# A two-layer recurrent mixing kernel: full-height rank matmuls, the variance in PSUM, and a new order of the steps on all engines

## The edit

The stack and w2 get 128 rows in place of 98; rows 98 to 127 of the stack are set to 1.0 once and those of w2 to 0, so they add nothing. The group norm's variance plus epsilon is kept in a free quarter of the PSUM bank bank_n instead of SBUF. All plans have new ticks, and so a new order. The plans of ScalarE, VectorE and the DMA queue are cut here to what the text speaks of.

```diff
-        w2 = sb("w2", [RANK2_ROWS, RANK2_COLS], F32R)
+        w2 = sb("w2", [P, RANK2_COLS], F32R)
...
-        v_eps = sb("v_eps", [P, P])
...
+        v_eps = bank_n[:, 2 * P:3 * P]
...
                 mm(in_bank_a[f"{MIX_NAMES[f]}{h}"][:, :], w2[:, (2 * f + h) * P:(2 * f + h + 1) * P],
-                   t_stack[0:RANK2_ROWS, f, :])\
+                   t_stack[:, f, :])\
                     .then_inc(a_m, 1)
...
             plan_pe = (
-                (872, a_transpose, 0), (874, a_transpose, 1), (987, a_rank1, 0), (1046, a_rank1, 1),
-                (1224, a_rank2_w, 0), (1333, a_rank2_w, 1), (1353, a_rank2_k, 0), (1366, a_rank2_k, 1),
-                (1595, a_decay1), (1727, a_rank2_v, 0), (1756, a_rank2_v, 1), (1791, a_decay2, 0),
-                (1849, a_decay2, 1), (1868, a_proj_k, 0), (1873, a_proj_k, 1), (1905, a_rank2_r, 0),
-                (1922, a_rank2_r, 1), (1960, a_proj_v, 0), (2134, a_proj_v, 1), (2217, a_rank2_g, 0),
-                (2291, a_rank2_g, 1), (2420, a_proj_r, 0), (2423, a_proj_r, 1), (2554, a_proj_g, 0),
-                (2604, a_proj_g, 1), (2619, a_headsum, 0), (2632, a_headsum, 1), (3927, c_center, 0),
-                (4261, c_center, 1), (4627, c_variance), (4958, c_rstd_spread, 0), (5124, c_rstd_spread, 1),
-                (5222, c_out_proj, 0), (5223, c_out_proj, 1), (5368, c_transpose, 0), (5448, c_transpose, 1),
-                (5491, c_ffn_key, 0), (5504, c_ffn_key, 1), (5543, c_ffn_gate, 0), (5663, c_ffn_gate, 1),
-                (5687, c_ffn_value, 0), (5713, c_ffn_value, 1),
-                *at(b_reduce, 2825, 3217, 3753, 3910),
+                (820, a_transpose, 0), (873, a_transpose, 1), (930, a_rank1, 0), (1014, a_rank1, 1),
+                (1248, a_rank2_w, 0), (1274, a_rank2_w, 1), (1359, a_rank2_k, 0), (1366, a_rank2_k, 1),
+                (1405, a_decay1), (1547, a_rank2_v, 0), (1592, a_rank2_v, 1), (1765, a_decay2, 0),
+                (1872, a_decay2, 1), (1945, a_proj_k, 0), (1967, a_proj_k, 1), (1994, a_rank2_r, 0),
+                (1999, a_rank2_r, 1), (2084, a_proj_v, 0), (2116, a_proj_v, 1), (2218, a_rank2_g, 0),
+                (2276, a_rank2_g, 1), (2328, a_proj_r, 0), (2352, a_proj_r, 1), (2391, a_proj_g, 0),
+                (2541, a_proj_g, 1), (2571, a_headsum, 0), (2619, a_headsum, 1), (3979, c_center, 0),
+                (4225, c_center, 1), (4402, c_variance), (4952, c_rstd_spread, 0), (5107, c_rstd_spread, 1),
+                (5175, c_out_proj, 0), (5194, c_out_proj, 1), (5335, c_transpose, 0), (5372, c_transpose, 1),
+                (5461, c_ffn_key, 0), (5562, c_ffn_key, 1), (5639, c_ffn_gate, 0), (5674, c_ffn_gate, 1),
+                (5724, c_ffn_value, 0), (5750, c_ffn_value, 1),
+                *at(b_reduce, 3092, 3110, 3720, 3930),
             )
...
             plan_act = (
-                (60, a_sums), (450, a_squares), (912, a_norm), (1011, a_shift_row), (1018, a_affine, 0),
...
+                (94, a_sums), (427, a_squares), (692, a_norm), (877, a_shift_row), (881, a_affine, 0),
...
             def rank2_hi(n, c):
                 act.wait_ge(raw0_loaded, 16)
-                act.copy(w2[:, :], raw_w2[0]).then_inc(w2_hi, 1)
+                act.wait_ge(w2_zero, 1)
+                act.copy(w2[0:RANK2_ROWS, :], raw_w2[0]).then_inc(w2_hi, 1)
...
-            opening_act = ((578, decay2_hi), (851, rank2_hi), (973, rank2_l1_hi),)
+            opening_act = ((150, rank2_hi), (290, decay2_hi), (1130, rank2_l1_hi),)
...
             plan_pool = (
-                (816, a_rstd_), (1064, a_before, 0), (1120, a_before, 1), (2092, a_mix_add, MW, 0),
-                (2155, a_mix_add, MW, 1), (2157, a_mix_add, MK, 0), (2168, a_mix_add, MK, 1),
-                (2170, a_mix_add, MV, 0), (2260, a_mix_add, MV, 1), (2300, a_mix_add, MR, 0),
-                (2385, a_mix_add, MR, 1), (2419, a_mix_add, MG, 0), (2482, a_mix_add, MG, 1), (2669, a_ruk_, 0),
-                (2691, a_ruk_, 1), (5437, c_keep_), (5520, c_rstd_), (5643, c_key_add, 0), (5644, c_key_add, 1),
-                (5654, c_gate_add, 0), (5686, c_gate_add, 1), (5708, c_square_relu, 0), (5740, c_square_relu, 1),
-                *at(b_product, 2685, 2688, 2778, 2800, 3229, 3389, 3443, 3446, 3600, 3637, 3721, 3778, 3852, 3924, 3961, 4056),
+                (955, a_rstd_), (1181, a_before, 0), (1183, a_before, 1), (1781, a_mix_add, MW, 0),
+                (2007, a_mix_add, MW, 1), (2262, a_mix_add, MK, 0), (2299, a_mix_add, MK, 1),
+                (2310, a_mix_add, MV, 0), (2384, a_mix_add, MV, 1), (2465, a_mix_add, MR, 0),
+                (2545, a_mix_add, MR, 1), (2612, a_mix_add, MG, 0), (2616, a_mix_add, MG, 1), (2666, a_ruk_, 0),
+                (2696, a_ruk_, 1), (5520, c_rstd_), (5545, c_keep_), (5614, c_key_add, 0), (5630, c_key_add, 1),
+                (5642, c_gate_add, 0), (5704, c_square_relu, 0), (5706, c_gate_add, 1), (5711, c_square_relu, 1),
+                *at(b_product, 2700, 2710, 2794, 2991, 3102, 3247, 3606, 3707, 3788, 3864, 3888, 3911, 4059, 4071, 4079, 4090),
             )
...
-            pool.memset(t_stack[0:RANK2_ROWS, :, :].bitcast(F32), 1.0).then_inc(ones_ready, 1)
+            pool.memset(t_stack[:, :, :].bitcast(F32), 1.0).then_inc(ones_ready, 1)
...
-            opening_dve = ((14, decay2_lo), (606, rank2_lo), (927, rank2_l1_lo),)
+            opening_dve = ((0, decay2_lo), (257, rank2_lo), (733, rank2_l1_lo),)
+            dve.memset(w2[96:P, :].bitcast(F32), 0.0).then_inc(w2_zero, 1)
```

More of the change, by code:

```diff
@@ L207, in build @@
         w2_hi, w2_ready, w2_kept, init_done = map(sem, ("w2_hi", "w2_ready", "w2_kept", "init_done"))
-        pow_ready, ones_ready = sem("pow_ready"), sem("ones_ready")
+        pow_ready, ones_ready, w2_zero = sem("pow_ready"), sem("ones_ready"), sem("w2_zero")
         raw_wd_loaded, wd_hi, wd_ready, wd_kept = map(sem, ("raw_wd_loaded", "wd_hi", "wd_ready", "wd_kept"))
@@ L410, in switch_rest @@
                     sp.dma_start(wa[:, REST_A:PROJ_A], weights_a[1, :, REST_A:PROJ_A]).then_inc(wa_loaded, 16)
-                    sp.dma_start(words(w2[:, :]), rank2_l1).then_inc(wa_loaded, 16)
+                    sp.dma_start(words(w2[0:RANK2_ROWS, :]), rank2_l1).then_inc(wa_loaded, 16)
                     sp.dma_start(words(wd[:, :]), decay2_l1).then_inc(wa_loaded, 16)
@@ L488, in _ @@
             plan_sp = (
[L489 to L493, removed]
+                (1267, next_x), (2697, next_t, 0), (2801, next_t, 1), (3026, switch_front), (3160, next_g),
+                (3178, front_valid), (3418, keep_v, 0), (3680, next_states), (3729, switch_rest), (3982, keep_v, 1),
+                (4035, rest_valid), (4246, switch_proj), (4462, proj_valid), (4996, next_row_c), (5295, switch_norm),
+                (5317, norm_valid), (6167, next_residual), (6367, switch_ffn), (6474, ffn_valid), (7171, store),
+                *at(widen_v, 3726, 3544, 3727, 3672, 3733, 3864, 3901, 4006, 4097, 4122, 4219, 4168, 4220, 4240, 4380, 4561),
             )
@@ L986, in _ @@
             plan_act = (
-                (60, a_sums), (450, a_squares), (912, a_norm), (1011, a_shift_row), (1018, a_affine, 0),
[L988 to L1000, removed]
+                (94, a_sums), (427, a_squares), (692, a_norm), (877, a_shift_row), (881, a_affine, 0),
+                (895, a_affine, 1), (1234, a_tanh, 0), (1243, a_ranks_hi, 0), (1299, a_tanh, 1),
@@ new lines, in _ @@
+                (1325, a_ranks_hi, 1), (1816, a_decay_tanh), (1840, a_decay_hi), (1974, a_decay_exp, 0),
+                (2005, a_decay_exp, 1), (2116, a_keys, 0), (2120, a_keys, 1), (2189, a_values, 0),
+                (2295, a_values, 1), (2333, b_keys, 0), (2363, a_bonus_weights), (2502, b_decay, 0),
+                (2540, a_receptances, 0), (2546, a_receptances, 1), (2776, a_gate, 0), (2818, a_gate, 1),
+                (2837, b_keys, 1), (2926, b_decay, 1), (4249, c_centred, 0), (4324, c_squares, 0),
@@ new lines, in _ @@
+                (4362, c_centred, 1), (4409, c_shift_row), (4611, c_squares, 1), (4725, c_var_eps),
+                (4726, c_root_sq, 0), (4804, c_root_sq, 1), (4947, c_root_sq, 2), (5244, c_sums, 0),
+                (5303, c_sq_sums, 0), (5340, c_sums, 1), (5367, c_sq_sums, 1), (5550, c_norm), (5567, c_affine, 0),
+                (5622, c_key_parts, 0), (5638, c_affine, 1), (5646, c_key_parts, 1), (5671, c_gate_parts, 0),
+                (5703, c_relu_, 0), (5705, c_gate_parts, 1), (5730, c_relu_, 1), (5739, c_sigmoid, 0),
@@ L1001, in _ @@
+                (5740, c_sigmoid, 1),
+                *at(b_init, 2512, 2636, 2659, 2668, 2717, 2800, 2808, 2854, 3041, 3109, 3268, 3397, 3652, 3729, 3733, 3833),
             )
@@ L1260, in _ @@
             plan_dve = (
[L1261 to L1271, removed]
@@ L1272, in _ @@
-                *at(b_scan, 2522, 2524, 2525, 2610, 2628, 2655, 2684, 2720, 2827, 2829, 3149, 3462, 3529, 3602, 3783, 3790),
+                (1037, a_xx_, 0), (1117, a_xx_, 1), (1195, a_ranks_lo, 0), (1223, a_ranks_lo, 1),
```

(11 more changed lines are left out.)

## The program it belongs to

```python
xa = _ln(x, ln1_w, ln1_b)
sx = concatenate([state[:, i0 + 1][:, None], xa[:, :-1]], axis=1) - xa
t = tanh((xa + sx * maa_x) @ maa_w1).reshape(B, L, 5, -1)
m = einsum('blfd,fdc->blfc', t, maa_w2)            # rank 32, five mixes w k v r g
xw = xa + sx * (maa_w + mw)                         # and xk, xv, xr, xg alike
w = exp(-exp(time_decay + tanh(xw @ decay_w1) @ decay_w2))
r, k, v, g = xr @ Wr.T, xk @ Wk.T, xv @ Wv.T, silu(xg @ Wg.T)
def step(s, inp):                                   # scan over the tokens
    a = k_l[..., :, None] * v_l[..., None, :]
    out = einsum('bhs,bhst->bht', r_l, faaaa * a + s)
    return a + w_l[..., None] * s, out
y = ((y - gm) * rsqrt(gv + EPS)) * gn_w + gn_b      # group norm by head
x = x + y * g @ Wo.T
xc = _ln(x, ln2_w, ln2_b)
sxc = concatenate([state[:, i0][:, None], xc[:, :-1]], axis=1) - xc
rr = sigmoid((xc + sxc * fmaa_r) @ fWr.T)
kk = square(relu((xc + sxc * fmaa_k) @ fWk.T))
x = x + rr * (kk @ fWv.T)
```

## Baseline

| | before |
|---|---|
| time, median of 3 runs | 1009.34 us (1009.33 to 1011.03) |
| profiled execution | 1009.64 us, span 1007.8 us |
| PE busy | 837.8 us (83%) |
| DVE busy | 803.0 us (80%) |
| POOL busy | 744.9 us (74%) |
| ACT busy | 614.3 us (61%) |
| chain that ended last | PE 49%, ACT 12%, DVE 10%, issue 9%, POOL 3% |
| rank matmul, 98 rows x 512 columns, x160 | 530 ns mean |
| b_reduce matmul, x512 records | 632 ns mean |

### Profiler output for the unedited kernel

One profiled execution on the slowest core, in us unless ns is written; L12 is line 12 of the kernel. 1 busy time (PEld: TensorE's weight loads), 2 busy tenths in 40 slices (PEclk: granted clock), 3 DMA queues, 4 the chain that ended last, 5 costly groups with the idle time before them and its releaser, 6 DMA issues.

```text
span 1007.8 us, 13839 instructions
## 1 busy us (share of the span) xinstructions
PE 837.8 (83%) x3424; PEld 433.3 (43%) x3424; DVE 803.0 (80%) x1125; ACT 614.3 (61%) x1669; POOL 744.9 (74%) x730
## 2 busy tenths in 40 slices
PE   2669798989899898989898989989898989765645
PEld 1223244445454444444454545444544445342433
DVE  2279999999999898989999999989898999872211
ACT  4435457586766767575858676676858584725232
POOL 2369788788888889797878889888988787853012
PEclk9798799999999999999999999999999999987758
DMA  8154534453444434474544544443535343420100
GB/s 284 39 166 128 164 98 147 127 161 113 145 137 137 136 118 140 137 222 124 155 126 145 165 151 134 133 133 118 149 123 156 112 143 117 125 84 0 43 0 21
DMA packets 97151, 127.41 MB, mean 126 GB/s; under 512 B 18984, under 2 KB 52264, under 8 KB 96816
## 3 DMA queue, kind: packets, MB, share of 16 engines
q1 hardware_dynamic: 97072, 126.53, 41.7%
HBM read 93.21 MB, written 17.54 MB: 110 GB/s over the span
## 4 chain that ended last, share of the span: by engine, by line
PE 49%; ACT 12%; DVE 10%; issue 9%; POOL 3%; ACTq 0%; DVEq 0%; POOLq 0%
PE bank L502 48%; ACT xc L954 2%; ACT shifted L963 2%; ACT xk L964 2%; DVE o_sb L1238 2%; POOL xk L1058 2%; ACT xk L983 2%; DVE x L1244 2%; DVE a_in L1185 2%; DVE S L1200 2%; DVE xf L1159 1%; DVE bank L1232 1%; ACT unused L779 1%; ACT unused L787 1%; PE bank L715 1%
## 5 line engine op out<-in xcount | busy, mean ns | idle before, releaser
L1089 POOL TENSOR_TENSOR rS<-S,r_sb 128x512 f32<-128x512 f32 x256 | 323.6, 1277 | 41.3 <-DVE S L1200 29.5
L1200 DVE TENSOR_TENSOR_SCAN S<-bank,a_in 128x512 f32<-128x512 f32 x256 | 307.6, 1213 | 6.4 <-issue 6.4
L502 PE MATMUL bank<-xf,wa 128*128 128x512 f32 x576 | 273.9, 608 | 8.3 <-ACT k_sb L871 4.8
L1075 POOL TENSOR_TENSOR xf<-xf,xa 128x512 f32<-128x512 f32 x160 | 187.3, 1185 | 87.2 <-DVE xf L1159 87.2
L1185 DVE TENSOR_TENSOR a_in<-bank,v_wide 128x504 f32<-128x504 f32 x256 | 167.2, 669 | 7.7 <-ACT bank L885 5.8
L502 PEld LDWEIGHTS bank<-xf,wa 128*128 128x128 f32 x576 | 104.8, 193 | 114.5 <-issue 102.9
L1159 DVE TENSOR_TENSOR xf<-bank,sx 128x512 f32<-128x512 f32 x160 | 105.3, 685 | 24.1 <-PE bank L502 22.1
L502 PE MATMUL bank<-xk,wc 128*128 128x512 f32 x128 | 68.4, 660 | 36.0 <-POOL xk L1058 34.5
L502 PE MATMUL bank<-wc,o_sb 128*128 128x256 f32 x256 | 68.1, 411 | 23.1 <-DVE x L1244 14.3
L1252 DVE SCALAR_TENSOR_TENSOR bank<-xk,bank 128x512 f32<-128x512 f32 x32 | 22.3, 696 | 80.3 <-PE bank L502 78.8
L502 PE MATMUL bank<-t_stack,w 98*128 98x512 f32 x160 | 76.1, 530 | 8.4 <-DMA t_stack<-lo 6.2
(11 more groups left out here) (100 smaller groups left out, 1467.0 us busy)
## 6 DMA issues: line engine op xcount, KB each, us to landing
v_wide<-v_kept SPq DMA_DIRECT2D x256, 256.0 KB, 3.5
t_stack<-hi SPq DMA_DIRECT2D x128, 64.0 KB, 2.4
v_kept<-v_sb SPq DMA_DIRECT2D x32, 256.0 KB, 2.8
x_in<-x SPq DMA_DIRECT2D x8, 512.0 KB, 4.5
x<-x SPq DMA_DIRECT2D x8, 512.0 KB, 5.1
t_stack<-lo SPq DMA_DIRECT2D x64, 64.0 KB, 2.0
layer_out<-x SPq DMA_DIRECT2D x8, 512.0 KB, 3.5
x_in<-layer_out SPq DMA_DIRECT2D x8, 512.0 KB, 4.8
```

The lines of the kernel that those rows point to most:

```text
L502: return pe.matmul(o, l, r, start=start, stop=stop, skip_group_check=True)
L1075: pool.tensor_tensor(o, o, xa[:, h, :, 1:], ALU.add).then_inc(a_xf, 1)
L1089: pool.tensor_tensor(rS[:, i % 8, :], S[:, i % 4, :], r_sb[:, c, i // HS, :], ALU.mult).then_inc(b_rS, 1)
L1200: dve.tensor_tensor_scan(S[:, i % 4, :], bank_w[:, :], a_in[:, i % 4, :], 0.0, ALU.mult, ALU.add).then_inc(b_S, 1)
```

## On the chip

New time over old: 0.9568, so faster.

The changed kernel takes 965.9 us (median of 4 runs, 965.2 to 966.0), against 1009.3 us: 43.4 us less, a ratio of 0.9568 (95% interval 0.9551 to 0.9584).

A forecast was written before the change was run, and what follows sets the result against it. TensorE and VectorE were taken to bind the steady part together. From 1009.3 us, minus 18 us for waits that go, plus 3 us at the opening, gave about 995 us, range 980 to 1013 us.

The forecast's parts named there:

- The zero rows and the PSUM operand: Stack rows 98 to 127 cost nothing in rank matmuls; variance in PSUM changes two small operations by hundredths of a microsecond.
- The waits that go, 3 us an item: Three TensorE waits (1.9, 0.9 and 0.3 us) go through the new order: about 3 us an item, 48 us in 16.
- The key matmul's wait for GpSimd: First FFN key matmul's 1.9 us an item wait for GpSimd's add goes, with about 4 us more work ahead.
- The transpose, credited with most of 0.9 us: A transpose put between the output projection's two halves, where TensorE waits 0.9 us, helps remove that wait.
- The root spread, priced at 0.3 us for a wait of TensorE: Root spread put ahead of the value projection removes a TensorE wait of 0.3 us an item.
- The discount to 40%: Only 40% of the 48 us counted, minus 18 us: VectorE would need over 96% busy, and new waits appear at a_decay1.
- decay1 and the paired head reductions moved up, as the way to a slower kernel: Now before the GpSimd products they need, they stall TensorE over 3 us an item: about 1020 us; slower given 0.26.
- The opening, +3 us: First item's squares stand behind the weight casts; layer norm begins near 16 us, not 12.8 us, costing about 3 us.
- the end, nothing: The kernel's end stays a chain of latencies, with no change in time counted.

## Review

### Why the forecast had the direction right and the size wrong

**The main cause.** The time fell by 43.4 us because an item of the pipeline became 3.0 us shorter (54.73 to 51.71 us, read from the starts of a VectorE operation that runs once an item), and it became shorter because all five plans were reordered together. With the new data layout and all old plans the kernel took 1006.6 us, 2 us below before. With only TensorE's plan new it took 1140.2 us, with only TensorE's plan old 1076.8 us. Of the steps put back, one counts most: the root spread, the matmuls by which TensorE hands the group norm's root back to VectorE, now stands ahead of the first value projection. With this step alone put back behind it, the changed kernel took 996.4 us, 30 us more, because VectorE then stood 2.5 us an item (at most 0.2 us in the changed kernel) waiting for the spread, with all its later steps in line behind it. The first head sum put back behind the first FFN key matmul cost 11 us, a mix multiplication put back between the scaled and gated group norm 9 us, and all three with a transpose, 38 us. The single costs add up to 50 us and so overlap. These runs show which places the gain cannot do without, not that they suffice, and the plans of VectorE, ScalarE and GpSimd were never exchanged singly.

**Where 3.0 us an item came from.** TensorE was busy 409.5 of the 450 us between 250 and 700 us before and 425.5 after, so of an item it worked 49.8 and idled 4.9 us before, and worked 48.9 and idled 2.8 us after. So 2.1 us are waits that went. The other 0.9 us are busy time with the same matmuls. Groups that follow without a wait overlap on TensorE: in the kernel before one group ran from 520.89 us for 1.96 us and the next began at 522.68 us, 0.17 us before its end; a wait takes that overlap away. The waits fell from 59 in 8.2 items to 47 in 8.7, or from 7.2 to 5.4 an item, which by this overlap makes an estimated 0.3 us. But other neighbours overlap by 0.07 us (a rank matmul from 512.57 us for 0.79 us, the variance from 513.29 us) or 0.56 us (the decay projection from 511.25 us for 1.88 us, that rank matmul), so the estimate can be anything from 0.1 to 1.0 us, and how the 0.9 us divide stays open.

**The zero rows and the PSUM operand, taken as free.** Right within 2 us: rank matmuls of 128 rows had a mean of 535 ns against 530 ns of 98 rows, in the same order. ScalarE's add of epsilon fell from 372 to 350 ns with its result in PSUM. The Trainium skill, "ScalarE: Activation LUTs", section "Step-by-step: what each stage is for", says that PSUM is ScalarE's faster destination; the trace agrees, by 22 ns. No run tells which of the two changes made the 2 us that the kernel with the new data and the old plans was shorter by.

**The waits that go, 3 us an item.** I added up three waits of TensorE. The item became 3.0 us shorter, and that this agrees is luck, since the parts did not come out as forecast: TensorE's idle time fell by 2.1 us an item, not 3. The key matmul's wait for GpSimd went from 1.9 to 0.9 us and not to zero: b_reduce (a head reduction), the centring and the projection, which I counted as new work ahead of it, had stood ahead of it already; only the head sum was added, 1.0 us. The wait for the residual between the halves of the output projection halved to 0.5 us.

**The transpose, credited with most of 0.9 us.** Wrong as a reason. Moved alone in the kernel before, between the two halves of the output projection, it changed nothing (1008.4 us, ratio 0.9997): the wait for the residual, between the halves, fell by 0.4 us and the wait in front of them rose by 0.6 us. It had been filling the gap before.

**The root spread, priced at 0.3 us for a wait of TensorE.** Among the waits this is the term that was most mis-sized. In the new order its place is worth about 1.9 us an item (53.64 against 51.71 us with the step alone put back), six times the price, since I looked at the wait that it filled on TensorE and not at the engine that waits for its result. VectorE takes its steps strictly in order, so a wait at its head delays all behind it. The Trainium skill, "TensorE: Matmul & The Clock Gate", section "Architectural detail: the array is 16× 32×32, not 1× 128×128", calls the queues of ScalarE and VectorE strict FIFO; the trace agrees, with the 2.5 us gap on VectorE's timeline. Yet the same move in the kernel before gave 1012.2 us, 3 us more: there TensorE stood 1.0 us for a root that was not ready. In the changed kernel the variance is computed right behind the last value matmuls, the root is ready 2.6 us sooner after them, and the spread comes 10.1 instead of 13.3 us after their start without waiting. That the early spread needs this early variance is read from the timelines; no run moved the variance alone.

**The discount to 40%.** This is the step that failed and put the time outside the range. I took 48 us of waits and kept 18 (40% would be 19), as VectorE would have to be over 96% busy to give all of it and as new waits would appear where the decay projection is moved up. VectorE got to 95.2% in the steady part, the large new waits did not come, and the stretch of 15 items between the first and the last group norm gave 43.5 us in place of the forecast 18. A load of 91% was no ceiling but the trace of an engine that waits in its own turn: VectorE idled 4.8 us an item before and 2.4 us after. The discount had no row behind it. Without it the sum would have been 964 us, near the measured 965.9 us, but by the luck of the parts above.

**decay1 and the paired head reductions moved up, as the way to a slower kernel.** It did not happen: GpSimd's plan had its additions moved with decay1, and neither a wait for them nor one for GpSimd's products shows for TensorE in the changed kernel. With TensorE's plan alone new (1140.2 us) decay1 did wait, but only 0.7 us an item; the waits of 4.2 and 2.0 us for VectorE, which I had not named, and the granted clock of 0.93 made the most of that loss.

**The opening, +3 us, and the end, nothing.** The opening was right in mechanism: the layer norm begins at 16.38 us (forecast near 16) instead of 12.80 us. By the first group norm 2.0 us of that were left (131.66 to 133.65 us). From the last group norm to the end the kernel became 2.3 us shorter, which the forecast had left unchanged; the two cancel.

### What to carry to other kernels

When engines run fixed orders, two of them at 91% busy need not be at a bound; here both went to 94 and 95%. Count what each engine's order holds between asking for a result and needing it, on every engine, and price a moved step by who waits for its result, not by the gap that it fills. A filler moved from one gap to its neighbour won nothing; 1.0 us of independent work put inside a delay that other engines set was worth 0.6 us an item. An order belongs to all engines together: one engine's good order in the others' old ones cost 13% here, three times what the whole set gained.

### What the runs showed of the hardware that was not expected

VectorE's first Newton operation (128x128, result in SBUF) took a mean of 319 ns with its operand in SBUF and 291 ns with it in PSUM, in the same order of steps. That is not because PSUM is the faster source. In the last two items of the kernel before, where GpSimd did nothing at that moment, the operation took 0.22 us from SBUF; from PSUM, with the new data and the old plans, it took 0.28 us there. In the other 14 items it took 0.33 to 0.34 us from SBUF, and it ended 0.08 to 0.09 us behind a GpSimd operation that ran beside it:

```profile
514.24 1.19 POOL L1075 TENSOR_TENSOR xf<-xf,xa 128x512 f32<-128x512 f32 x1 [1.53 <-DVE xf L1159]
515.18 0.33 DVE L1213 TENSOR_SCALAR root<-v_eps 128x128 int32<-128x128 int32 x1
...
895.21 0.22 DVE L1213 TENSOR_SCALAR root<-v_eps 128x128 int32<-128x128 int32 x1
```

and with TensorE's new plan alone in the kernel before, where GpSimd's operation ended later:

```profile
137.07 1.28 POOL L1089 TENSOR_TENSOR rS<-S,r_sb 128x512 f32<-128x512 f32 x1 [4.92 <-PE bank L502]
137.22 1.22 DVE L1213 TENSOR_SCALAR root<-v_eps 128x128 int32<-128x128 int32 x1
```

The same operation so took from 0.22 to 1.22 us from SBUF, by what GpSimd had running, while with the new data and the old plans it took 0.29 us from PSUM beside GpSimd operations that started and ended at the same points as before. So the move to PSUM took the operation out of GpSimd's way, which saved 0.04 us an item.

As the profile draws it, a wait of TensorE costs a little more than its idle time, since groups that follow without one overlap, by 0.07 to 0.56 us in the places measured.
